# Two-layer graph network on one core: the order of sums, turns, copies, adds and one-hots in layer 1

### Which function is being tuned?

```python
z = jnp.einsum('nd,hdf->nhf', h, W)
es = jnp.einsum('nhf,hf->nh', z, a_src)
ed = jnp.einsum('nhf,hf->nh', z, a_dst)
e = jax.nn.leaky_relu(es[src] + ed[dst], SLOPE)
e = jnp.where(e == 0.0, NEG, e)
m = jax.ops.segment_max(e, dst, num_segments=N)
...
ex = jnp.exp(e - m[dst])
denom = jax.ops.segment_sum(ex, dst, num_segments=N)
...
alpha = ex / safe
out = jax.ops.segment_sum(alpha[:, :, None] * z[src], dst, num_segments=N)
...
x = _layernorm(x + _L0_gnn_ref(...), axis=-1)
x = _layernorm(x + _L1_gnn_ref(x, ...), axis=-1)
```

### What does the change do?

In layer 1's pass TensorE does the sum of g-1 ahead of the turn of g-2. ScalarE copies the window of g-2 (g-1 before), into two buffers by turns. VectorE adds group g-3 (g-2 before), right behind the score's first reduction, and makes the one-hot of g at the end of the group. The turned windows lie in another bank of PSUM. The gathers of g wait only until the sum of g-4 is done. The completion of node chunks follows the longer lag.

```diff
@@ -64,6 +64,7 @@
 NEG_NEAR = -40.0
 PARTS = 3
 LAG = 2
+LAG1 = 3
 WEIGHT_LOADS = 6
 
 
@@ -113,9 +114,9 @@
         part = sb("part", [P, 1])
         ones_row = sb("ones_row", [1, P])
         plan = sb("plan", [1, 3, GROUPS], I32)
-        agg_sb = sb("agg_sb", [WIN, ROW])
+        agg_two = sb("agg_sb", [WIN, 2, ROW])
+        agg_sb = agg_two[:, 0, :]
         expo = sb("expo", [P, RING, J * HEADS])
-        iota_i = sb("iota_i", [P, WIN], I32)
         iota = sb("iota", [P, WIN])
         ident = sb("ident", [P, P])
         mean_w = sb("mean_w", [P, P])
@@ -154,6 +155,7 @@
         dst_raw = early[:, 12 * D:12 * D + GROUPS * J].bitcast(I32)
         firsts = early[:, 20 * D:20 * D + 2 * GROUPS].bitcast(I32).rearrange("p (a n) -> p a n", a=2)
         is_before = early[:, 32 * D:32 * D + GROUPS]
+        iota_i = early[:, 46 * D:46 * D + WIN].bitcast(I32)
         wz_tmp = early[:, 40 * D:44 * D].rearrange("p (m n) -> p m n", n=D)
         att = hot_t[:, :].bitcast(F32).rearrange("p (a n) -> p a n", a=2)
         plan_f = early[0:1, 24 * D:24 * D + 3 * GROUPS].rearrange("p (a n) -> p a n", a=3)
@@ -226,6 +228,8 @@
         banks = [psum[:, n, :] for n in range(8)]
         agg_ps, turn_ps = banks[4], banks[5]
         iota_turn = [banks[n][:, 512 - WIN:512] for n in (6, 7)]
+        turned_ps = banks[0][:, WIN:WIN + D].rearrange("p (k n) -> p k n", k=HALF)
+        den_turned = banks[0][0:HEADS, WIN + D:2 * WIN + D]
         iota_ps, expo_ps = banks[1][:, 0:WIN], banks[1][:, WIN:WIN + J * HEADS]
 
 
@@ -409,20 +413,14 @@
             again = int(layer == 1 and not begun)
 
             def body(i, u, g):
-                close = layer == 1 and begun
+                summed = layer == 1 and begun
                 if not first_round(i):
-                    pool.wait_ge(L.agg_ready if close else L.group_done, g - RING + 1 + close)
+                    pool.wait_ge(L.agg_ready if summed else L.group_done, g - RING + 1)
                     pool.sem_inc(passed, 1)
                 pool.wait_ge(L.idx_in[u], 16 * (i + again) + 16)
                 if not first_round(i):
                     pool.sem_inc(passed, 1)
-                if close:
-                    gather(L, table, width, u, filled(g), range(J // 2))
-                    pool.wait_ge(L.edge_done, g)
-                    pool.sem_inc(passed, 1)
-                    gather(L, table, width, u, filled(g), range(J // 2, J))
-                else:
-                    gather(L, table, width, u, filled(g))
+                gather(L, table, width, u, filled(g))
             rounds(pool, body, begun=begun, peeled=1)
 
         def turn(pe, L, dst_sem):
@@ -685,15 +683,14 @@
                                      start=(j == 0), stop=(j == J - 1))
                 last.then_inc(L.agg_ready, 1)
 
-            def turn_lagged(g, early):
+            def turn_lagged(u, g, early):
                 pe.wait_ge(L.agg_copied, g + 1)
                 if not early:
                     pe.wait_ge(L.group_done, g)
                 pe.sem_inc(passed, 1)
                 for k in range(HALF):
-                    pe.transpose(banks[3][:, k * WIN:(k + 1) * WIN], agg_sb[:, k * P:(k + 1) * P], ident[:, :])
-                pe.transpose(banks[3][0:HEADS, HALF * WIN:(HALF + 1) * WIN], agg_sb[:, D:ROW],
-                             ident[:, :]).then_inc(L.turned, 1)
+                    pe.transpose(turned_ps[:, k, :], agg_two[:, u % 2, k * P:(k + 1) * P], ident[:, :])
+                pe.transpose(den_turned, agg_two[:, u % 2, D:ROW], ident[:, :]).then_inc(L.turned, 1)
 
             def sum_first(u, g):
                 pe.wait_ge(L.onehot_ready, g + 1)
@@ -724,10 +721,10 @@
                 if n >= 2 and not fast:
                     extras((u - 2) % RING, g - 2)
                 if fast:
-                    if n >= 2:
-                        turn_lagged(g - 2, n == 2)
                     if n >= 1:
                         sum_lagged((u - 1) % RING, g - 1, n < 3)
+                    if n >= 2:
+                        turn_lagged((u - 2) % RING, g - 2, n == 2)
                     spread_ed(i, u + 1, g + 1)
                     return
                 if n >= 1:
@@ -744,9 +741,9 @@
             if layer == 1:
                 x_part(c0 if fast else 0)
             if fast:
-                turn_lagged(GROUPS - 2, False)
                 sum_lagged(RING - 1, GROUPS - 1, False)
-                turn_lagged(GROUPS - 1, False)
+                turn_lagged(RING - 2, GROUPS - 2, False)
+                turn_lagged(RING - 1, GROUPS - 1, False)
             else:
                 sum_first(RING - 1, GROUPS - 1)
                 turn_first(GROUPS - 1, False)
@@ -768,9 +765,11 @@
                     act.wait_ge(L.group_done, g)
                 copy_window(L.agg_copied)
 
-            def copy_lagged(u, g):
+            def copy_lagged(u, g, early=False):
                 act.wait_ge(L.agg_ready, g + 1)
-                act.copy(agg_sb[:, 0:width], banks[4 + u % 2][0:WIN, 0:width]).then_inc(L.agg_copied, 1)
+                if not early:
+                    act.wait_ge(L.turned, g - 1)
+                act.copy(agg_two[:, u % 2, :], banks[4 + u % 2][0:WIN, 0:width]).then_inc(L.agg_copied, 1)
 
             def extras(g):
                 windows = act.value_load(plan[0:1, 1, bass.ds(g, 1)], min_val=1, max_val=CHUNKS * 8)
@@ -800,8 +799,9 @@
                     if fast:
                         ins = act.activation(expo_ps, expo[:, u, :], ACT.Exp)
                     ins.then_inc(L.summed, 1)
-                    if not start and fast:
-                        copy_lagged((u - 1) % RING, g - 1)
+                    if fast:
+                        if not (first_round(i) and g < 2):
+                            copy_lagged((u - 2) % RING, g - 2, first_round(i) and g < 4)
                     elif not start:
                         copy_first(g - 1, first_round(i) and g == 1)
                 if not start and not fast:
@@ -811,13 +811,14 @@
 
                 def finish_nodes(c, done):
                     x_part(c)
-                    rest(c, done if isinstance(done, int) else done - 1)
+                    rest(c, done if isinstance(done, int) else done + 1 - LAG1)
             else:
                 finish_nodes = mlp_act(act, 6, 6)
             c0 = rounds(act, body, finish_nodes if fast else None, ends=1)
             if layer == 1:
                 x_part(c0 if fast else 0)
             if fast:
+                copy_lagged(RING - 2, GROUPS - 2)
                 copy_lagged(RING - 1, GROUPS - 1)
             else:
                 copy_first(GROUPS - 1, False)
@@ -836,7 +837,10 @@
                 parts = banks[0][:, 0:J * PARTS * HEADS].rearrange("p (j q h) -> p j h q", j=J, q=PARTS)
                 dve.wait_ge(L.edge_done, g + 1)
                 dve.tensor_reduce(js(score[:, 2, :]), parts, AX.X, ALU.add)
-                dve.drain()
+                if not (first_round(i) and g < LAG1):
+                    finish((u - LAG1) % RING, g - LAG1)
+                else:
+                    dve.drain()
                 dve.wait_ge(L.rows_in[u], 16 * J * (i + 1))
                 dve.tensor_tensor(js(score[:, 0, :]), js(score[:, 2, :]), rows[:, u, :, D:ROW], ALU.add)
                 dve.tensor_scalar(score[:, 1, :], score[:, 2, :], es_top[:, 0:1], None, ALU.add)
@@ -859,9 +863,8 @@
 
             def add_turned(base):
                 at = bass.ds(base, WIN)
-                dve.tensor_tensor(acc[:, :, at], acc[:, :, at],
-                                  banks[3][:, 0:HALF * WIN].rearrange("p (k n) -> p k n", k=HALF), ALU.add)
-                dve.tensor_tensor(den[:, at], den[:, at], banks[3][0:HEADS, HALF * WIN:(HALF + 1) * WIN], ALU.add)
+                dve.tensor_tensor(acc[:, :, at], acc[:, :, at], turned_ps, ALU.add)
+                dve.tensor_tensor(den[:, at], den[:, at], den_turned, ALU.add)
 
             def make_hot_t(i, u, g):
                 dve.wait_ge(L.dst_in[u % 2], 32 * i + 16 * (u // 2) + 16)
@@ -910,11 +913,7 @@
                                   ALU.is_equal).then_inc(L.onehot_ready, 1)
 
             def body(i, u, g):
-                if fast:
-                    if not (first_round(i) and g < 2):
-                        dve.wait_ge(L.agg_ready, g - 1)
-                    make_onehot_psum(u % 2, offsets(g))
-                else:
+                if not fast:
                     make_onehot(u % 2, offsets(g), L.onehot_ready)
                 if layer == 0:
                     dve.wait_ge(L.rows_in[u], 16 * J * (i + 1))
@@ -954,9 +953,11 @@
                                           ALU.mult).then_inc(L.msg_ready, 1)
                 if fast and layer == 1:
                     make_hot_t(i, u + 1, g + 1)
-                back = 1 + fast
-                if not (first_round(i) and g < back):
-                    finish((u - back) % RING, g - back)
+                    if not (first_round(i) and g < 2):
```

(7 more changed lines are left out.)

### What does the profiler show before the change?

How to read it: one execution, slowest core, us unless ns; L and a number is a source line. 1 busy time by engine, 2 the same in 40 slices (tenths; PEclk the granted TensorE clock), 3 DMA queues, 4 the chain that set the end, 5 groups by cost and what they waited for, 6 DMA issues and landing times.

```text
span 4926.9 us, 51301 instructions
## 1 busy us (share of the span) xinstructions
PE 2897.2 (59%) x12812; PEld 2316.5 (47%) x12813; DVE 2667.1 (54%) x4471; ACT 759.8 (15%) x1302; POOL 3304.3 (67%) x3229
## 2 busy tenths in 40 slices
PE   5666676767767677766844444444454544444454
PEld 4555565555556565655633333333333333333333
DVE  5544555445445455554655555555555555555565
ACT  2111111212121122211410000101010011111111
POOL 7777777777777777777456666666666666666564
PEclk9888888989889889988977777777777777777777
DMA  5444444444444444444354444444444444444443
GB/s 161 132 131 130 136 135 136 130 128 133 128 134 136 133 134 130 130 135 126 108 143 137 133 133 137 128 135 131 135 132 133 131 132 131 133 129 137 122 138 99
DMA packets 321267, 650.03 MB, mean 132 GB/s; under 512 B 149823, under 2 KB 170537, under 8 KB 321225
## 3 DMA queue, kind: packets, MB, share of 16 engines
q0 software_dynamic: 150272, 413.00, 29.4%
q1 hardware_dynamic: 164681, 230.37, 14.6%
q10 hardware_dynamic: 6272, 6.19, 0.4%
HBM read 636.22 MB, written 13.08 MB: 132 GB/s over the span
## 4 chain that ended last, share of the span: by engine, by line
issue 23%; PE 20%; another core or an unknown queue 19%; POOL 13%; DVE 12%; DVEq 7%; ACT 4%; DMA 2%; POOLq 0%; ACTq 0%; SPq 0%
POOL rows L403 13%; PE psum L1019 10%; PE psum L1027 3%; DVE rows L1147 3%; PE psum L684 2%; ACT rows L1091 2%; DVE rows L1142 2%; DVE hot_t L872 2%; DVEq L881 1%; DVEq L1163 1%; PE psum L1036 1%; DVEq L839 1%; DVE rows L953 1%; DVEq L877 1%
## 5 line engine op out<-in xcount | busy, mean ns | idle before, releaser
L403 POOL DMA_INDIRECT rows<-in_x,idx x1568 | 1765.8, 1126 | 617.4 <-issue 455.9
L403 POOL DMA_INDIRECT rows<-z_tab,idx x1568 | 1503.3, 959 | 906.8 <-issue 444.3
L1147 DVE TENSOR_TENSOR rows<-rows,psum 128x2048 f32<-128x2048 f32 x196 | 448.5, 2288 | 963.5 <-PE psum L1019 519.3
L684 PE MATMUL psum<-rows,onehot 128*128 128x260 f32 x3136 | 909.7, 454 | 0.0
L1019 PE MATMUL psum<-weights,edge_room 128*128 128x256 f32 x3136 | 860.6, 437 | 11.8 <-issue 9.3
L684 PEld LDWEIGHTS psum<-rows,onehot 128*128 128x128 f32 x3136 | 720.4, 236 | 151.4
L1019 PEld LDWEIGHTS psum<-weights,edge_room 128*128 128x128 f32 x3136 | 693.6, 227 | 127.7 <-issue 12.2
L1027 PE MATMUL psum<-rows,onehot 128*128 128x256 f32 x3136 | 708.8, 379 | 0.0
L1027 PEld LDWEIGHTS psum<-rows,onehot 128*128 128x128 f32 x3136 | 595.8, 190 | 81.0
L1091 ACT ACTIVATE rows<-rows 128x2048 f32<-128x2048 f32 x196 | 374.4, 1910 | 1594.6 <-DVE rows L1147 1563.5
L1142 DVE TENSOR_TENSOR rows<-rows,b_edge 128x2048 f32<-128x2048 f32 x196 | 449.4, 2293 | 185.5 <-DMA rows<-in_x,idx 129.4
(11 more groups left out here) (144 smaller groups left out, 1578.4 us busy)
## 6 DMA issues: line engine op xcount, KB each, us to landing
dst_t<-in_dst_jp SPq DMA_DIRECT2D x197, 512.0 KB
edge_room<-in_edge_t SPq DMA_DIRECT2D x196, 512.0 KB
rows<-in_x,idx POOLq DMA_INDIRECT x1568
rows<-z_tab,idx POOLq DMA_INDIRECT x1568
z_tab<-edge_room SPq DMA_DIRECT2D x14, 455.0 KB, 5.6
idx<-in_src_idx SPq DMA_DIRECT2D x392, 4.0 KB
dst_t<-in_x_t SPq DMA_DIRECT2D x14, 448.0 KB
rows<-in_x_t SPq DMA_DIRECT2D x14, 448.0 KB, 5.3
```

The source lines that it names most:

```text
L403: nc.gpsimd.indirect_dma_start(rows[0:count, u, j, 0:width], None, table, bass.IndirectOffsetOnAxis(ap=idx[0:count, u, j:j + 1], axis=0)). ...
L684: last = pe.matmul(banks[4 + u % 2][0:WIN, 0:width], onehot[:, u % 2, j, :], rows[:, u, j, 0:width], start=(j == 0), stop=(j == J - 1))
L1147: dve.tensor_tensor(all_rows, all_rows, psum[:, 0:PAIRS, :].rearrange("p b (j d) -> p (b j) d", j=2), ALU.add).then_inc(added, 1)
```

### How long did it take before?

| what | value |
|---|---|
| timed, median of 3 | 4384.68 us (4376.0 to 4387.87) |
| profiled execution, span | 4926.9 us |
| layer 1's pass in the profile | about 2600 to 4900 us |
| VectorE (DVE) busy | 2667.1 us (54%) |
| TensorE (PE) busy | 2897.2 us (59%) |
| GpSimd (POOL) busy | 3304.3 us (67%) |
| ScalarE (ACT) busy | 759.8 us (15%) |

### Faster or slower?

Run time went down by 1.5%.

The kernel with the change takes 4316.01 us (median of four runs, 4312.62 to 4317.9), against 4383.1 us before on the same chip: a ratio of 0.985, with a 95% interval of 0.9837 to 0.9862. That is 67 us faster; 115 were forecast. The profiled execution of after spans 4310.8 us, as long as its timed runs.

What follows compares the result with a forecast made beforehand. The prediction took a loop of waits among gathers, sums, one-hot and spread to bound layer 1's edge pass. A good quarter of about 420 us, about 115 us, off 4383.1 us gave 4270 us, between 4140 and 4395 us.

Steps and rivals of the forecast that it cites:

- GpSimd's waits: Layer 1's edge pass: gathers start one sum earlier without their middle wait; GpSimd waits 110 of 600 us.
- the size: Layer 1's edge pass: about 420 us lost if all GpSimd waiting went; a good quarter expected, about 115 us.
- the chunks as a limit: Layer 1: the 14 node chunks still stop VectorE, one reason to expect only about 115 of 420 us.
- no engine is full: Layer 1's edge pass: GpSimd at 491 of 600 us; waits among gathers, sums, one-hot and spread set the pace.
- the reordering as a gain: Layer 1's edge pass: sums no longer wait for ScalarE's copy, adds find turned windows ready; no separate size.
- The feared loss: Layer 1: sums wait for late one-hots, 239 us in all; a third on the loop gives 4465 us; slower, chance 0.15.

### Why was the prediction right in direction and too large?

**The main cause.** Nearly the whole gain is stalls of GpSimd that ended. It issues the gathers of layer 1 at 1.26 us each, and it was already nearly full. In a second profile of the unchanged kernel, as long as its timed runs, the stalls stood only behind completed node chunks (448 nodes that are normalised and stored between two rounds), at 13 places in the pass. At one of them, read step by step, the chunk made the sum come late (32.6 us after its group's first gather, against 25.4 us in a plain group), so that it missed the 30.2 us that the old wait, for the sum of the third group back, allowed. The new wait, for the fourth group back, allows a group more, about 40 us. GpSimd's idle time ahead of these gathers fell from 550.4 to 479.5 us, 70.9 us, and the timed runs fell by 67 us. With the new wait of the gathers alone, in the old order, the kernel took 4321.86 us, a ratio of 0.9841, which is that of the whole change (0.985).

**Right: GpSimd's waits.** Among the waits that the change shortens, the prediction named the gathers' own waits first, and they were the ones that counted.

**Wrong: the size.** It read 110 us of GpSimd's waits in 600 us of the profile, called some 420 us of layer 1 within reach, and took a good quarter of that, 115 us. The 110 us came from an execution that was 540 us longer than a timed one. In the second profile the same stretch has 35 us, and all of layer 1 has 71. The stretch was not typical either: it has six of the 13 places, so that 35 us in 600, carried to the 2044 us from the first to the last gather, would still give 119. What was there was 71 us, and all of it was gained. That a quarter of 420 us came within a factor of two of it was luck, as no row stood behind the quarter. The prediction did say that timed runs are shorter, but it still scaled from the rows.

**Wrong: the chunks as a limit.** The prediction counted the node chunks, as they stop VectorE, among the reasons why less would be gained. They were where the gain came from: a gather stalled behind the chunks and nowhere else, apart from 1.96 us and 0.79 us near the start of the pass.

**Wrong: "no engine is full".** The prediction counted the gap of 0.30 us ahead of each gather, came to 491 of 600 us for GpSimd, and took a loop of waits among the engines for the pace. In the second profile GpSimd issues 451 gathers in that stretch, 568 of 600 us at 1.26 us each, and after the change 478, which is all that fits (600/1.26 = 476). The pace is GpSimd's. VectorE's wait ahead of the score's reduction, 77.0 us in the stretched profile, is gone in the second one, where VectorE waits 115.1 us for gathered rows.

**Wrong: the reordering as a gain.** The prediction hoped for earlier sums and adds that find their window ready. With the reordering alone, and the gathers' old waits put back, the kernel took 4392.54 us, a ratio of 1.0003 (0.9993 to 1.0012). The timelines fit this. In a plain group after the change the first gather is at 3094.50 and the sum ends at 3119.46, 25.0 us later; before it was 25.4 us. The sum no longer stands behind the turn (0.67 us from the turn's start to the sum's in the plain group before), but it waits 0.85 us for the later one-hot.

```profile
3094.50 0.95 POOL L407 DMA_INDIRECT rows<-z_tab,idx  x1 [0.30 <-issue]
...
3103.30 0.95 POOL L407 DMA_INDIRECT rows<-z_tab,idx  x1 [0.30 <-issue]
...
3107.78 0.19 DVE L845 TENSOR_TENSOR score<-score,rows 128x32 f32<-128x32 f32 x1 [3.21 <-DMA rows<-z_tab,idx]
...
3112.76 1.22 DVE L911 TENSOR_TENSOR onehot<-dst_off,psum 128x1024 f32<-128x1024 f32 x1
...
3114.11 5.35 PE L682 MATMUL psum<-rows,onehot 128*128 128x260 f32 x16 [0.85 <-DVE onehot L911]
```

This is the timeline of after, one group from its first gather to its sum. At the next completed chunk the sum is nearly as late as at the one before the change:

```profile
3104.56 0.95 POOL L407 DMA_INDIRECT rows<-z_tab,idx  x1 [0.30 <-issue]
...
3131.21 5.33 PE L682 MATMUL psum<-rows,onehot 128*128 128x260 f32 x16 [4.06 <-issue]
...
3134.83 0.95 POOL L407 DMA_INDIRECT rows<-z_tab,idx  x1 [0.30 <-issue]
```

The group's first gather is at 3104.56 and its sum ends at 3136.54, 32.0 us later. The old wait would have held the gather at 3134.83 until then; with the new one it starts on time.

**The feared loss did not come.** The prediction's way to a slower kernel was a sum that waits for the late one-hot, up to 239 us over the pass. The sum does wait, 0.85 us in the plain group above, but GpSimd, which sets the pace, does not wait for it: without the reordering the kernel was no faster (4321.86 us, 0.9841, against 0.985).

**Both waits had to go for the whole gain.** The gathers had two waits, one for an older sum and one in the middle of a group for a spread. With the first loosened alone the kernel took 4367.69 us (0.9957, 20 us less), with the second removed alone 4388.07 us (1.0), with both 4321.86 us (0.9841, 68 us less). The spread that the second wait asks for comes behind the late sum on TensorE, so with the first loosened GpSimd stops half a group later for much the same reason: at one chunk 4.16 us in one piece, where it had been 3.57, 0.94 and 2.12 us.

### What carries over to other kernels?

Set a profile's span beside the timed runs before its waits are priced: waits read from a stretched execution name the right engine and the wrong size. Count an issuing engine's fixed gap as work, and take its time for one instruction in a plain stretch (here 1.26 us a gather) times their number from the time that the pass takes; what is left is all that loosening its waits can bring. When a producer waits twice for things that come one behind the other on the same queue, loosen both or expect only a part (here 20 of 68 us from one, nothing from the other).

### What did the runs show of the hardware?

Two profiles of the same unchanged kernel spanned 4926.9 and 4384.5 us, with a mean granted clock of TensorE of 0.805 and 0.85. Their gathers took nearly the same time, 959 and 954 ns; what differed most were waits: 906.8 and 550.4 us of idle time ahead of layer 1's gathers, 617.4 and 478.3 us ahead of layer 0's. What stretched the first was not tried and stays open.

After the change, the last gather of the plain group whose first is at 3094.50 is recorded until 3104.25, and VectorE, which waits for the rows, starts on them at 3107.78, 3.5 us later. The Trainium skill, "Perfetto Trace Analysis", section "DMA Instruction — SWDGE (GPSIMD)", says that the recorded end of such a transfer is when its descriptors have been written, and not when the data has moved; the trace agrees, with those 3.5 us. In the second profile of the unchanged kernel the late sum that begins at 2895.49 has a modelled end of 2900.32, and the gather that it released begins at 2901.21, 0.89 us later.
